# Chosen-token attention on one NeuronCore: V's halves exchange banks, evictions and products change places

## The chip, the cores and the metric

The kernel runs on one core of one Trainium2 chip. The metric is the device time of one execution in microseconds (us). Before the change the median of three runs is 853.67 us (853.42 to 857.38).

## What is computed

Two blocks with gates work on x of shape (4, 1024, 256): a cross attention to a short context, then a feed-forward replacement that adds a light and a heavy attention. The light one is local, in windows of 64 tokens. The heavy one sees tokens that a router chose, 128 for the queries and 256 for the keys of each of the 4 batches, and it is this part that the change touches:

```
def heavy_attn(xq, ctx, scores_kv, gamma, Wq, Wkv, Wout, null_kv):
    xq = _rms(xq, gamma)
    ctx = _rms(ctx, gamma)
    q = (xq @ Wq.T).reshape(b, -1, H, DH).transpose(0, 2, 1, 3)
    kv = (ctx @ Wkv.T).reshape(b, -1, H, 2 * DH).transpose(0, 2, 1, 3)
    k, v = (kv[..., :DH], kv[..., DH:])
    v = v * scores_kv[:, None, :, None]
    ...
    k = jnp.concatenate([nk, k], axis=2)
    v = jnp.concatenate([nv, v], axis=2)
    sim = jnp.einsum('bhid,bhjd->bhij', q, k) * SCALE
    attn = jax.nn.softmax(sim, axis=-1)
    o = jnp.einsum('bhij,bhjd->bhid', attn, v)
    o = o.transpose(0, 2, 1, 3).reshape(b, -1, H * DH)
    return o @ Wout.T
out = out.at[br, iq].set(heavy)
```

There are 8 heads of width 64 (H, DH), so Q, K and V have 512 columns; one null key and one null value are put in front of the 256 chosen ones (nk, nv). The rows that come out replace the null row at the 128 query tokens of their batch.

## The kernel before, in words

The program is written engine by engine, with semaphores. Cross attention comes first, windowed attention with the router second, and the chosen tokens last, in `chosen_attention` (L1473 to L1785): the last 95 us or so, all four batches one after the other, in an order written out by hand for each engine. Each engine has its own queue and works it off in order; a wait at its head holds all behind it.

One batch n goes through these steps. GpSimd (POOL) normalises the gathered rows (`normalise`, L1548, L1550); TensorE (PE) turns them into PSUM banks 4 and 5 (`turn`, L1536); VectorE (DVE) scales them by gamma into `xT` (`scale_turned`, L1522). PE multiplies Q into bank 6 (L1684) and K's two halves into banks 4 and 5 (L1689); ScalarE (ACT) evicts them to `QT` (L1571) and `KT` (L1574). PE multiplies V's two halves, 128 tokens each, into the two banks of `v_banks` (L1700), and DVE copies them to `V` (L1616), which is kept for two batches. PE scores (L1712 for the null key, L1716); DVE takes the maxima (`maxima`, L1621, L1625), and shifts the null scores (L1627); ACT takes the exponentials with their sums (`weigh`: eight at L1580, the null's at L1585 between the two halves). DVE multiplies by the reciprocal of the sums (`normalise`, L1635 to L1643). PE turns the probabilities in four groups of four transposes through banks 4 and 5 (`turn_probs`, L1728) and the null's (`turn_null`, L1735); ACT evicts groups 0 and 2 (L1589) and the null's (L1593), DVE groups 1 and 3 (L1647). PE multiplies by V into bank 6 (L1766) and adds the null value (L1770); DVE copies that to `OT` (L1665); PE projects (L1779); DVE adds the gathered rows (L1671), and POOL scatters them to the output (L1563).

The batches overlap by one: while batch b's probabilities are turned and multiplied, batch b + 1 is scored and weighed, and batch b + 2 is turned and multiplied by the weights. So in round b of the loops PE does: null and first two groups of b, scores of b + 1, last two groups and value products of b, transposes of b + 2, projection of b, then Q, K and V of b + 2. Before the loop, Q, K and V of batch 0, the transposes of batch 1, the scores of batch 0, and Q, K and V of batch 1 stand in a row. Batch numbers start at 0, so batch 3 is the last and has no next one to overlap with: its probabilities are turned after the projection of batch 2.

The semaphores that count: `v_made` (one for each half of V that DVE copied), `kt_made` and `q_made` (ACT's evictions), `probs_made` (DVE's products, one per group), `even_made` and `odd_made` (evicted groups of ACT and of DVE).

Of the kernel before, what the change touches and what calls it, by code (L numbers as in the profile page):

```python
# [11 lines left out]
ACT = mybir.ActivationFunctionType  # L12
# [42 lines left out]
def flat(ap):  # L55
    return ap.rearrange("p a b -> p (a b)")
# [1416 lines left out]
def chosen_attention(nc, k, ps, d, sems):  # L1473
# [3 lines left out]
    with ExitStack() as stack:  # L1477
# [6 lines left out]
        mx, sm, rc = s.sb("mx", [P, H]), s.sb("sm", [P, H]), s.sb("rc", [P, H])  # L1484
        pT, p0T, OT = s.sb("pT", [P, H, 2, P]), s.sb("p0T", [H, P]), s.sb("OT", [P, HP * P])
        bank_v, null_ps, p0_ps, bank_o = ps[6], ps[7][:, 0:H], ps[7][0:H, P:2 * P], ps[7][:, C:2 * C]
        v_banks = (ps[6], ps[4])

        def head_bank(h):

# [33 lines left out]
        def turn(pe, n):  # L1524

            if n == 0:
                pe.wait_ge(xn_first, 1)
            else:
                pe.wait_ge(xn_made, n)
            if n == 1:  # L1530

                pe.wait_ge(kt_made, 2)
                pe.wait_ge(v_made, 2)
            for c in range(CC):
                for j in range(3):
                    ins = pe.transpose(ps[4 + c][:, P * j:P * (j + 1)], xn[:, n % 2, j, P * c:P * (c + 1)], ident[:])  # L1536
                ins.then_inc(x_turned, 1)
# [28 lines left out]

        def scalar(act):

            def queries_keys(n):
                act.wait_ge(q_mult, n + 1)  # L1570
                act.activation(QT[:].rearrange("p k n -> p (k n)"), ps[6], ACT.Copy, scale=SCALE).then_inc(q_made, 1)  # L1571
                for i in range(2):
                    act.wait_ge(k_mult, 2 * n + i + 1)
                    act.activation(flat(KT[:, 2 * i:2 * i + 2]), ps[4 + i], ACT.Copy).then_inc(kt_made, 1)  # L1574

            def weigh(b):
                act.wait_ge(max_made, 3 * b + 3)
                for half in range(2):
                    for h in range(4 * half, 4 * half + 4):
                        ins = act.activation(E[:, b % 2, h], head_bank(h), ACT.Exp, bias=mx[:, h:h + 1],  # L1580
                                             accum_out=sm[:, h:h + 1])
                    ins.then_inc(exp_made, 1)
                    if half == 0:
                        act.wait_ge(shifted, b + 1)
                        act.activation(e0[:], e0[:], ACT.Exp).then_inc(null_exp, 1)  # L1585

            def turned(b, g):
                act.wait_ge(p_turned, 4 * b + g + 1)
                act.activation(pT[:, 2 * g:2 * g + 2].rearrange("p h k n -> p (h k n)"), p_bank(g), ACT.Copy).then_inc(even_made, 1)  # L1589

            def null_turned(b):
                act.wait_ge(p0_turned, b + 1)
                act.activation(p0T[:], p0_ps, ACT.Copy).then_inc(p0_made, 1)  # L1593

            queries_keys(0)
            weigh(0)
            queries_keys(1)
            for b in range(B):
                last = b == B - 1
                if not last:  # L1600
                    null_turned(b)
                turned(b, 0)
                turned(b, 2)
                if last:
                    null_turned(b)
                else:
                    weigh(b + 1)
                if b + 2 < B:
                    queries_keys(b + 2)

        def vector(dve):
# [46 lines left out]
            for b in range(B):  # L1658
                last = b == B - 1
                turned(b, 1)  # L1660
                if not last:
                    maxima(b + 1)
                turned(b, 3)
                dve.wait_ge(pv_done, b + 1)
                dve.tensor_copy(OT[:], bank_v).then_inc(oT_made, 1)  # L1665
                if b + 2 < B:
                    scale_turned(dve, b + 2)
                dve.wait_ge(projected, b + 1)
                if b == 0:
                    dve.wait_ge(z_gathered, 16 * B)  # L1670
                dve.scalar_tensor_tensor(out_rows[:, b], bank_o, tg[:, 1:2], Z[:, b], ALU.mult, ALU.add).then_inc(rows_made, 1)  # L1671
                if not last:
                    normalise(b + 1)
                if b + 2 < B:
                    values(b + 2)

        def tensor(pe):
# [14 lines left out]
                        ins.then_inc(k_mult, 1)  # L1692

            def values(n):
                pe.wait_ge(q_made, n + 1)
                for j in range(2):
                    if j == 1:
                        pe.wait_ge(kt_made, 2 * n + 1)
                    for c in range(CC):
                        ins = pe.matmul(v_banks[j], xT[:, c, P * (j + 1):P * (j + 2)], Wkv[:, c, IN:2 * IN],  # L1700
                                        start=(c == 0), stop=(c == CC - 1))
                    ins.then_inc(v_mult, 1)
# [44 lines left out]
            for b in range(B):  # L1747
                last = b == B - 1
                if not last:
                    pe.wait_ge(v_made, 2 * (b + 1) + 2)  # L1750
                    pe.wait_ge(kt_made, 2 * (b + 1) + 2)
                    turn_null(b)
                turn_probs(b, 0)
                turn_probs(b, 1)
                if not last:
                    score(b + 1)
                turn_probs(b, 2)
                turn_probs(b, 3)
                if last:
                    turn_null(b)  # L1760
                for p in range(HP):
                    pe.wait_ge(odd_made if p % 2 else even_made, 2 * b + p // 2 + 1)
                    for kc in range(2):
                        for j in range(2):
                            hh = 2 * p + j
                            pe.matmul(bank_v[DH * j:DH * (j + 1), P * p:P * (p + 1)], V[:, b % 2, kc, DH * hh:DH * (hh + 1)],  # L1766
                                      pT[:, hh, kc], start=(p == 0 and kc == 0), stop=False, skip_group_check=True)
                pe.wait_ge(p0_made, b + 1)
                for p in range(HP):
                    ins = pe.matmul(bank_v[:, P * p:P * (p + 1)], NV[:, P * p:P * (p + 1)], p0T[:], start=False, stop=True,  # L1770
                                    skip_group_check=True)
                ins.then_inc(pv_done, 1)
                if b + 2 < B:
                    turn(pe, b + 2)
                pe.wait_ge(oT_made, b + 1)
                if not last:
                    pe.wait_ge(shifted, b + 2)
                for p in range(HP):
                    ins = pe.matmul(bank_o, OT[:, P * p:P * (p + 1)], Wo[:, p], start=(p == 0), stop=(p == HP - 1))  # L1779
                ins.then_inc(projected, 1)  # L1780
                if b + 2 < B:
                    queries_keys(b + 2)
                    values(b + 2)
# [112 lines left out]
```

## Time and profile before

| | us |
|---|---|
| median of 3 runs | 853.67 |
| lowest, highest | 853.42, 857.38 |
| the profiled execution | 852.01 |
| its span, first to last instruction | 850.2 |
| PE busy | 819.9 (96%) |
| DVE busy | 519.6 (61%) |
| ACT busy | 518.9 (61%) |
| POOL busy | 258.4 (30%) |

The times are of whole executions; the profile is of one of its own, whose span leaves out what lies around the instructions. Busy shares cover the whole program and its three stages. The chain that ended last is followed back from the last instruction: each piece is the work that the next one waited for, or the piece before it on its engine. A timeline gives an engine's instructions in order, repeated ones merged, with the idle time before them and what ended it. Matmuls are pipelined, and one that starts from a wait shows its whole length, where one in a stream adds less.

### The profile page before, as it was taken

The page shows a single profiled execution, that of the slowest core. Times are in us where ns is not written, and L with a number is a line of the kernel's source. Part 1 is how long each engine was busy: PE and PEld are TensorE (multiplying, and loading weights), DVE is VectorE, ACT ScalarE, POOL GpSimd, SP SyncE. Part 2 cuts the span into 40 slices and gives each one's busy share as a digit, 9 for nine tenths or more (in the row PEclk, how much of TensorE's full clock was granted, in tenths as well). Part 3 has the DMA queues.
Part 4 walks back from the last instruction along what each step waited for, and adds up shares of the span by engine and source line. Part 5 has one row for each costly group of instructions (what it writes and reads, how often), then busy time and mean ns, then how long its engine had stood idle before and what let it go on. Part 6 is the DMA issues. An engine that isn't in the chain of part 4 may idle for free.

```text
span 850.2 us, 19933 instructions
## 1 busy us (share of the span) xinstructions
PE 819.9 (96%) x7374; PEld 711.6 (84%) x7374; DVE 519.6 (61%) x1498; ACT 518.9 (61%) x2088; POOL 258.4 (30%) x225
## 2 busy tenths in 40 slices
PE   7999999999999999899999999999999999998995
PEld 5789989998999899778888888888888777886774
DVE  1568876766667677853655356555776747735553
ACT  2588758776885798366764566645664366623331
POOL 1133304331422345103351124301543036643000
PEclk8999999999999999999999999999999999999998
DMA  9710100100000010200011001100011004210000
GB/s 256 251 50 27 39 27 13 37 31 20 25 27 35 14 35 29 75 2 2 27 33 44 1 2 33 45 25 2 8 39 45 14 15 155 64 56 14 7 7 12
DMA packets 31687, 34.93 MB, mean 41 GB/s; under 512 B 4144, under 2 KB 29808, under 8 KB 31600
## 3 DMA queue, kind: packets, MB, share of 16 engines
q1 hardware_dynamic: 29920, 30.80, 11.2%
q0 software_dynamic: 960, 2.62, 1.0%
q8 instruction: 49, 0.80, 0.4%
q10 hardware_dynamic: 720, 0.39, 0.2%
q14 instruction: 38, 0.31, 0.1%
HBM read 16.50 MB, written 13.11 MB: 35 GB/s over the span
## 4 chain that ended last, share of the span: by engine, by line
PE 83%; DVE 9%; ACT 5%; issue 1%; DMA 1%; POOL 0%; SPq 0%
PE psum L1310 15%; PE psum L686 13%; PE psum L650 11%; PE psum L1424 6%; PE psum L1445 4%; PE psum L1344 4%; PE psum L631 4%; PE psum L1455 3%; PE psum L1401 3%; PE psum L582 2%; PE psum L1351 2%; ACT cross_probs L399 2%; PE psum L1700 2%; PE psum L598 2%; PE psum L666 1%; PE psum L1432 1%
## 5 line engine op out<-in xcount | busy, mean ns | idle before, releaser
L399 ACT ACTIVATE cross_probs<-psum,cross_mx 128x77 f32<-128x77 f32 x512 | 160.7, 382 | 39.0 <-DVE cross_mx L481 38.8
L862 POOL TENSOR_TENSOR window_E<-window_E,window_wrc 128x768 f32<-128x768 f32 x64 | 93.6, 1474 | 226.8 <-DVE window_wrc L1223 226.4
L322 POOL TENSOR_TENSOR cross_probs<-cross_probs,cross_rc 128x1232 f32<-128x1232 f32 x32 | 72.1, 2252 | 207.2 <-DVE cross_rc L554 207.2
L399 ACT ACTIVATION_READ_ACCUMULATOR cross_probs<-psum,cross_mx 128x1 f32 x512 | 129.9, 264 | 0.0
L916 ACT ACTIVATE window_E<-psum,window_wmx 128x192 f32<-128x192 f32 x256 | 103.7, 437 | 23.4 <-DVE window_wmx L1172 23.3
L686 PE MATMUL psum<-cross_Uhi,cross_pThi 128*128 128x256 f32 x320 | 93.2, 291 | 2.9 <-DVE cross_pTlo L489 2.8
L686 PE MATMUL psum<-cross_Uhi,cross_pTlo 128*128 128x256 f32 x320 | 90.5, 283 | 0.0
L686 PE MATMUL psum<-cross_Ulo,cross_pThi 128*128 128x256 f32 x320 | 90.5, 283 | 0.0
L686 PEld LDWEIGHTS psum<-cross_Uhi,cross_pThi 128*128 128x128 f32 x320 | 61.1, 191 | 4.7 <-issue 2.9
L1172 DVE TENSOR_REDUCE window_wmx<-psum 128x4 f32<-128x768 f32 x64 | 58.2, 950 | 9.2 <-PE psum L1351 8.5
L1424 PE MATMUL psum<-window_WoT,window_OT 128*128 128x256 f32 x256 | 62.0, 385 | 1.0 <-ACT window_OT L957 1.0
L481 DVE TENSOR_REDUCE cross_mx<-psum 128x6 f32<-128x462 f32 (+1 forms) x96 | 53.2, 576 | 14.5 <-PE psum L650 14.4
L686 PEld LDWEIGHTS psum<-cross_Ulo,cross_pThi 128*128 128x128 f32 x320 | 61.3, 192 | 0.0
L939 ACT ACTIVATE window_wpT<-psum 128x512 f32<-128x512 f32 x64 | 34.7, 593 | 43.6 <-PE psum L1401 43.6
L686 PEld LDWEIGHTS psum<-cross_Uhi,cross_pTlo 128*128 128x128 f32 x320 | 61.2, 191 | 0.0
L916 ACT ACTIVATION_READ_ACCUMULATOR window_E<-psum,window_wmx 128x1 f32 x256 | 57.5, 225 | 0.0
L650 PE MATMUL psum<-cross_Ghi,cross_hThi 128*128 128x462 f32 (+1 forms) x192 | 55.2, 368 | 1.4 <-DVE cross_hTlo L457 1.0
L391 ACT ACTIVATE cross_pThi<-psum 128x512 fp32r<-128x512 f32 (+1 forms) x96 | 45.1, 579 | 17.4 <-PE psum L631 17.4
L650 PE MATMUL psum<-cross_Glo,cross_hThi 128*128 128x462 f32 (+1 forms) x192 | 52.0, 352 | 0.0
L1424 PEld LDWEIGHTS psum<-window_WoT,window_OT 128*128 128x128 f32 x256 | 46.1, 190 | 6.8 <-ACT window_OT L957 1.7
L650 PE MATMUL psum<-cross_Ghi,cross_hTlo 128*128 128x462 f32 (+1 forms) x192 | 51.6, 350 | 0.0
L489 DVE TENSOR_TENSOR cross_pTlo<-psum,cross_pThi 128x512 fp32r<-128x512 f32 (+1 forms) x96 | 51.3, 589 | 0.2 <-ACT cross_pThi L391 0.2
(250 smaller groups left out, 1952.5 us busy)
## 6 DMA issues: line engine op xcount, KB each, us to landing
all_XR<-x SPq DMA_DIRECT2D x4, 1024.0 KB, 13.3
x_rows<-cross_x1b SPq DMA_DIRECT2D x32, 128.0 KB, 1.7
all_XR<-cross_x1b SPq DMA_DIRECT2D x32, 128.0 KB, 2.0
z_rows<-all_XR SPq DMA_DIRECT2D x32, 128.0 KB, 1.7
out<-window_outb SPq DMA_DIRECT2D x32, 128.0 KB, 1.7
window_Wst<-WqkvT SPq DMA_DIRECT2D x1, 1536.0 KB, 6.2
cross_WqT<-xWqT SPq DMA_DIRECT2D x1, 1024.0 KB, 13.9
cross_Wo<-xWo SPq DMA_DIRECT2D x1, 1024.0 KB, 15.1
```

Source lines behind the costliest of these rows:

```text
L322: pool.tensor_tensor(pr, pr, cols(rc[:, t % 2], M), ALU.mult).then_inc(probs_made, 1)
L391: act.activation(pThi[:, 512 * j:512 * j + w], banks_p[j][:, 0:w], ACT.Copy).then_inc(phi_made, 1)
L399: ins = act.activation(probs[:, t % 4, at], banks_s[j][:, M * hd - c0:M * (hd + 1) - c0], ACT.Exp, bias=mx[:, t % 2, hd:hd + 1], accum_out ...
L481: dve.tensor_reduce(mx[:, t % 2, c0 // M:c1 // M], banks_s[j][:, 0:c1 - c0].rearrange("p (h m) -> p h m", m=M), AX_X, ALU.max, negate=True ...
L489: dve.tensor_tensor(pTlo[:, at], banks_p[q][:, 0:w], pThi[:, at].bitcast(F32), ALU.subtract).then_inc(plo_made, 1)
L650: ins = pe.matmul(banks_s[j][:, 0:c1 - c0], hh[:, t % 2, P * c:P * (c + 1)], g[:, c, c0:c1], start=(n == 0), stop=(n == len(passes) - 1))
L686: ins = pe.matmul(bank_o[:, 0:C], pt[:, P * q:P * (q + 1)], uu[:, q], start=(q == 0 and n == 0), stop=(q == KT - 1 and n == 2))
L862: pool.tensor_tensor(e, e, cols(rc[:, t % 2, 4 * g:4 * g + 4], 3 * W), ALU.mult).then_inc(probs_made, 1)
L916: ins = act.activation(E[:, t % 3, h], head_bank(h), ACT.Exp, bias=mx[:, t % 2, h:h + 1], accum_out=sm[:, t % 2, h:h + 1])
L1172: dve.tensor_reduce(mx[:, t % 2].rearrange("p (g i j) -> p g j i", i=2, j=2)[:, g], k["psum"][:, 2 * g:2 * g + 2, 0:6 * W].rearrange("p j ...
L1310: ins = pe.matmul(group_bank(n)[:], lhs, rhs, start=(q == 0), stop=(q == len(passes) - 1))
L1424: ins = pe.matmul(bank_o[:, 0:C], OT[:, P * p:P * (p + 1)], WoT[:, p], start=(p == 0), stop=(p == HP - 1))
```

## The change

V's halves exchange banks: the first goes to bank 4 and the second to bank 6 (`v_banks`), and each waits for what was evicted from its own bank. What PE does next then waits for the first half's copy alone: the transposes of batch 1 (`turn`) and the null transpose of each round. The wait for the second half's copy moves to the front of the value products. On ACT, the evictions of batch 1's Q and K no longer stand behind batch 0's exponentials: Q's is ahead of them, K's first half between their halves, K's second half behind. On DVE, the last batch's sums and products (`normalise(3)`) go ahead of the rows of batch 2.

```diff
-        v_banks = (ps[6], ps[4])
+        v_banks = (ps[4], ps[6])
...
             if n == 1:

                 pe.wait_ge(kt_made, 2)
-                pe.wait_ge(v_made, 2)
+                pe.wait_ge(v_made, 1)
...
                     if half == 0:
                         act.wait_ge(shifted, b + 1)
                         act.activation(e0[:], e0[:], ACT.Exp).then_inc(null_exp, 1)
+                        if b == 0:
+                            keys(1, 0)
...
             queries_keys(0)
+            queries(1)
             weigh(0)
-            queries_keys(1)
+            keys(1, 1)
...
                 if b + 2 < B:
                     scale_turned(dve, b + 2)
+                if b == B - 2:
+                    normalise(b + 1)
                 dve.wait_ge(projected, b + 1)
...
-                if not last:
+                if b < B - 2:
                     normalise(b + 1)
...
             def values(n):
-                pe.wait_ge(q_made, n + 1)
+                pe.wait_ge(kt_made, 2 * n + 1)
                 for j in range(2):
                     if j == 1:
-                        pe.wait_ge(kt_made, 2 * n + 1)
+                        pe.wait_ge(q_made, n + 1)
...
                 if not last:
-                    pe.wait_ge(v_made, 2 * (b + 1) + 2)
+                    pe.wait_ge(v_made, 2 * (b + 1) + 1)
                     pe.wait_ge(kt_made, 2 * (b + 1) + 2)
                     turn_null(b)
...
                 if last:
                     turn_null(b)
+                if not last:
+                    pe.wait_ge(v_made, 2 * (b + 1) + 2)
                 for p in range(HP):
```

`queries` and `keys` are the two parts of the old `queries_keys` of ACT, which now calls them. Since lines were added, L1571 stays, L1574 becomes L1575, L1580 L1586, L1616 L1625, L1643 L1652, L1671 L1682, L1700 L1711, L1735 L1746 and so on.

On ACT, from the evictions of batch 0's Q and K on, before the change (QT and KT are Q and K, E the exponentials, e the null's, p0T the turned null probabilities):

```order
L1571 ACTIVATE chosen_QT<-psum 128x512 [waits chosen_q_mult]
L1574 ACTIVATE chosen_KT<-psum 128x512 [waits chosen_k_mult] x2
L1580 ACTIVATE chosen_E,chosen_sm<-psum,chosen_mx 128x256 [waits chosen_max_made]
L1580 ACTIVATE chosen_E,chosen_sm<-psum,chosen_mx 128x256 x3
L1585 ACTIVATE chosen_e<-chosen_e 128x8 [waits chosen_shifted]
L1580 ACTIVATE chosen_E,chosen_sm<-psum,chosen_mx 128x256 x4
L1571 ACTIVATE chosen_QT<-psum 128x512 [waits chosen_q_mult]
L1574 ACTIVATE chosen_KT<-psum 128x512 [waits chosen_k_mult] x2
L1593 ACTIVATE chosen_p0T<-psum 8x128 [waits chosen_p0_turned]
```

and with it:

```order
L1571 ACTIVATE chosen_QT<-psum 128x512 [waits chosen_q_mult]
L1575 ACTIVATE chosen_KT<-psum 128x512 [waits chosen_k_mult] x2
L1571 ACTIVATE chosen_QT<-psum 128x512 [waits chosen_q_mult]
L1586 ACTIVATE chosen_E,chosen_sm<-psum,chosen_mx 128x256 [waits chosen_max_made]
L1586 ACTIVATE chosen_E,chosen_sm<-psum,chosen_mx 128x256 x3
L1591 ACTIVATE chosen_e<-chosen_e 128x8 [waits chosen_shifted]
L1575 ACTIVATE chosen_KT<-psum 128x512 [waits chosen_k_mult]
L1586 ACTIVATE chosen_E,chosen_sm<-psum,chosen_mx 128x256 x4
L1575 ACTIVATE chosen_KT<-psum 128x512 [waits chosen_k_mult]
L1601 ACTIVATE chosen_p0T<-psum 8x128 [waits chosen_p0_turned]
```

Batch 1's Q moved ahead of batch 0's exponentials, K's first half between their halves; K's second half stays behind them.

On DVE, from the copy of batch 2's OT on, before the change (out_rows are the rows, sm the sums, rc their reciprocals, pT the turned probabilities):

```order
L1665 COPY chosen_OT<-psum 128x512 [waits chosen_pv_done]
L1671 SCALAR_TENSOR_TENSOR chosen_out_rows<-psum,all_tg,chosen_Z 128x256 [waits chosen_projected]
L1635 TENSOR_TENSOR chosen_sm<-chosen_sm,chosen_e 128x4 [waits chosen_exp_made,chosen_null_exp]
L1637 RECIPROCAL chosen_rc<-chosen_sm 128x4 [waits chosen_sum_made]
L1643 TENSOR_TENSOR chosen_E<-chosen_E,chosen_rc 128x512 [waits chosen_sum_made]
...
L1643 TENSOR_TENSOR chosen_E<-chosen_E,chosen_rc 128x512 x2
L1647 COPY chosen_pT<-psum 128x512 [waits chosen_p_turned] x2
```

and with it:

```order
L1674 COPY chosen_OT<-psum 128x512 [waits chosen_pv_done]
L1644 TENSOR_TENSOR chosen_sm<-chosen_sm,chosen_e 128x4 [waits chosen_exp_made,chosen_null_exp]
L1646 RECIPROCAL chosen_rc<-chosen_sm 128x4 [waits chosen_sum_made]
L1652 TENSOR_TENSOR chosen_E<-chosen_E,chosen_rc 128x512 [waits chosen_sum_made]
...
L1652 TENSOR_TENSOR chosen_E<-chosen_E,chosen_rc 128x512 x2
L1682 SCALAR_TENSOR_TENSOR chosen_out_rows<-psum,all_tg,chosen_Z 128x256 [waits chosen_projected]
L1656 COPY chosen_pT<-psum 128x512 [waits chosen_p_turned] x2
```

The rows, which wait for PE's projection, moved behind the products, which wait for ACT alone.

On PE, V of a batch and the null transpose that follows it (batch 3's V, round 2), before the change:

```order
L1689 MATMUL psum<-chosen_xT,chosen_Wkv 128x256 x8
L1700 MATMUL psum<-chosen_Wkv,chosen_xT 128x512 [waits chosen_q_made]
L1700 MATMUL psum<-chosen_Wkv,chosen_xT 128x512
L1700 MATMUL psum<-chosen_Wkv,chosen_xT 128x512 [waits chosen_kt_made]
L1700 MATMUL psum<-chosen_Wkv,chosen_xT 128x512
L1735 MATMUL psum<-all_ident,chosen_e 8x128 [waits chosen_null_made,chosen_rows_made,chosen_kt_made,chosen_v_made]
```

and with it:

```order
L1700 MATMUL psum<-chosen_xT,chosen_Wkv 128x256 x8
L1711 MATMUL psum<-chosen_Wkv,chosen_xT 128x512 [waits chosen_kt_made]
L1711 MATMUL psum<-chosen_Wkv,chosen_xT 128x512
L1711 MATMUL psum<-chosen_Wkv,chosen_xT 128x512 [waits chosen_q_made]
L1711 MATMUL psum<-chosen_Wkv,chosen_xT 128x512
L1746 MATMUL psum<-all_ident,chosen_e 8x128 [waits chosen_null_made,chosen_rows_made,chosen_kt_made,chosen_v_made]
```

The instructions stand in the same order; the two waits changed places, and the last row asks for one copy of V fewer.

## Rows read from the trace of the kernel before

**Rows 1.** Spans and granted clock: core, span, clock as a share.
```profile
core 0: 850.2 us, clock 0.991
```

**Rows 2.** Chain that ended last, around batch 0: start, length, engine, tile, line.
```profile
762.09 3.45 PE psum L1700 x8
...
765.56 0.70 DVE chosen_V L1616
...
766.39 0.85 PE psum L1536 x6
...
771.74 1.93 ACT chosen_E L1580 x8
```

**Rows 3.** PE's timeline, chosen tokens: start, length, instruction, [idle before, releaser].
```profile
771.78 3.62 PE L1689 MATMUL psum<-chosen_xT,chosen_Wkv 128*128 128x256 f32 x16
...
780.61 0.27 PE L1735 MATMUL psum<-all_ident,chosen_e 128*8 128x128 f32 x1 [0.79 <-DVE chosen_V L1616]
...
793.21 3.62 PE L1689 MATMUL psum<-chosen_xT,chosen_Wkv 128*128 128x256 f32 x16
796.67 3.60 PE L1700 MATMUL psum<-chosen_Wkv,chosen_xT 128*128 128x512 f32 x8
801.05 0.27 PE L1735 MATMUL psum<-all_ident,chosen_e 128*8 128x128 f32 x1 [0.79 <-DVE chosen_V L1616]
...
830.47 3.31 PE L1779 MATMUL psum<-chosen_Wo,chosen_OT 128*128 128x256 f32 x8 [0.78 <-DVE chosen_OT L1665]
```

**Rows 4.** Chain that ended last, later rounds and the tail.
```profile
788.81 0.81 PE psum L1536 x6
789.62 1.97 PE psum L1779 x8
...
801.32 0.87 PE psum L1728 x8
...
838.35 0.63 PE psum L1728 x4
838.98 0.11 PE psum L1735
```

**Rows 5.** Stretches: length, busy (count) PE, PEld, DVE, ACT, POOL, PEclk, DMA.
```profile
831.00:834.40 3.40, 2.78 (x7) 1.69 (x5) 0.55 (x2) 0.00 (x0) 0.00 (x0) 0.50 0.00 0
834.40:846.00 11.60, 7.63 (x65) 5.86 (x65) 5.56 (x12) 1.46 (x3) 1.32 (x2) 1.00 0.03 11
```

**Rows 6.** DVE's timeline, chosen tokens.
```profile
763.84 0.69 DVE L1616 COPY chosen_V<-psum 128x512 f32<-128x512 f32 x1 [6.20 <-PE psum L1700]
...
776.11 1.28 DVE L1643 TENSOR_TENSOR chosen_E<-chosen_E,chosen_rc 128x512 f32<-128x512 f32 x2
...
788.85 0.69 DVE L1665 COPY chosen_OT<-psum 128x512 f32<-128x512 f32 x1 [1.83 <-PE psum L1770]
789.46 1.13 DVE L1522 TENSOR_SCALAR chosen_xT<-psum,window_gam 128x384 f32<-128x384 f32 x2
...
798.58 0.69 DVE L1616 COPY chosen_V<-psum 128x512 f32<-128x512 f32 x1 [3.18 <-PE psum L1700]
...
834.22 0.15 DVE L1635 TENSOR_TENSOR chosen_sm<-chosen_sm,chosen_e 128x4 f32<-128x4 f32 x1
...
837.52 0.68 DVE L1647 COPY chosen_pT<-psum 128x512 f32<-128x512 f32 x1
```

**Rows 7.** ACT's timeline, chosen tokens; last, a group by line: busy, mean ns.
```profile
773.64 0.48 ACT L1580 ACTIVATE chosen_E<-psum,chosen_mx 128x256 f32<-128x256 f32 x1
...
775.44 0.63 ACT L1571 ACTIVATE chosen_QT<-psum 128x512 f32<-128x512 f32 x1
775.91 1.13 ACT L1574 ACTIVATE chosen_KT<-psum 128x512 f32<-128x512 f32 x2
...
793.41 0.60 ACT L1571 ACTIVATE chosen_QT<-psum 128x512 f32<-128x512 f32 x1 [3.31 <-PE psum L1684]
...
L889 ACT ACT_TABLE_LOAD x5 | 6.4, 1283 | 0.1
```

More of the change, by code:

```diff
@@ L1567, in scalar, with queries, keys, queries_keys @@
         def scalar(act):
-            def queries_keys(n):
+            def queries(n):
                 act.wait_ge(q_mult, n + 1)
                 act.activation(QT[:].rearrange("p k n -> p (k n)"), ps[6], ACT.Copy, scale=SCALE).then_inc(q_made, 1)
+            def keys(n, i):
+                act.wait_ge(k_mult, 2 * n + i + 1)
+                act.activation(flat(KT[:, 2 * i:2 * i + 2]), ps[4 + i], ACT.Copy).then_inc(kt_made, 1)
+            def queries_keys(n):
+                queries(n)
                 for i in range(2):
-                    act.wait_ge(k_mult, 2 * n + i + 1)
-                    act.activation(flat(KT[:, 2 * i:2 * i + 2]), ps[4 + i], ACT.Copy).then_inc(kt_made, 1)
+                    keys(n, i)
             def weigh(b):
```

## Prediction

> **What bounds the kernel now.** The profiled execution took 852.01 us, its span 850.2 us [rows 1]; the median of the three runs is 853.67, 1.66 above it. I work in the span's time and take the sum off the median. A measurement of this kernel can tell about 0.5% (4.27 us) from no change.
>
> I first read the chain of waits, in order of time, over the last 95 us, where all the edits lie. In most of that stretch it names PE, piece after piece; the interesting places are where it leaves PE. Around batch 0 it does so twice [rows 2]: PE finishes V's second half at 765.53 and waits until 766.39 for DVE to copy that half; and PE's V product of batch 1 waits for ACT, whose eight exponentials, from 771.74 on, stand ahead of Q's eviction at 775.44 [rows 7]. PE's own timeline gives the hole behind V with its releaser [rows 3]: 0.79 us before the null transpose at 780.61, behind batch 1's V, and 0.79 again at 801.05, behind batch 2's (a third like them, behind batch 3's, is 0.78). At the end the chain leaves PE for DVE: after the projection of batch 2 (830.47, 3.32 long) come the adding of rows, the products by the reciprocal and a copy, all on DVE, and PE runs unbroken only from 838.35 on [rows 3, 4, 6]. Last, the stretches by granted clock show one drop in this stage: half of full speed, 1.2 GHz, from 831.0 to 834.4, right behind the 0.78 us that PE stands idle for OT [rows 3, 5].
>
> **The change part by part.** No instruction is added or removed, on any engine or DMA queue; only waits and places change. POOL's instructions, its gathers and its scatters keep their order.
>
> *A, batch 1's transposes no longer wait for V's second copy.* They fill banks 4 and 5; V's first half, now in bank 4, has its copy started at 763.84 [rows 6], 1.69 us before PE asks. Gone: 766.39 − 765.53 = 0.86, and a little more: the six transposes take 0.85 when started from a wait [rows 2] and 0.81 in an unbroken stream [rows 4]. Gain 0.90. What is late next is nothing: DVE's second copy of V ends at 766.26, and its scaling for batch 1 some 1.1 later, while PE scores until 769.0.
>
> *B, Q and K of batch 1 evicted amid the exponentials.* Everything up to the combined maxima, which release the exponentials at 771.74, comes 0.90 earlier: 770.84. But ACT now evicts Q first. In batch 2 Q's eviction starts 0.20 after PE begins K (793.21, 793.41), so here it starts at 771.78 − 0.90 + 0.20 = 771.08, and ACT's next instruction follows 0.47 later, as 775.44 and 775.91 show [rows 3, 7]: 771.55, in place of 771.74. The first half and the small exponential take 1.90 (771.74 to 773.64), so K's eviction starts at 773.45 (its product, half of K's 3.46 after 770.88 and 0.20 more, is ready at 772.81), and the second half starts at 773.92, 0.28 later than before. What a copy between two exponentials costs, no row shows; the spacing 0.47 is the low end, its whole length 0.60 the high end (0.26 more, for two). I take the spacing, since the neighbours in [rows 7] overlap so.
> PE starts V at 770.88 + 3.46 = 774.34 and finds K's first half out at 773.45 + 0.60 + 0.04 = 774.09: no wait. DVE now sets the pace: its last two products (776.11, 1.28 long) end 0.28 later than before, 777.67, and the copy of V's first half starts just under their end, 777.59; that half is ready since 774.34 + 1.91 = 776.25 (796.67 to 798.58 in batch 2 [rows 3, 6]). The copy takes 0.69, the hand-over 0.04, so PE turns the null probabilities at about 778.33 and not at 780.61. A and B together: **2.28 us**, with 0.39 of waiting left behind V. The second copy ends at 778.96, and DVE is next wanted 1.18 after PE's start, at 779.5; the value products, which now wait for that copy, start some 5 us later.
>
> *C, the same hole in batches 2 and 3.* V's first half goes to bank 4, which waits for K's eviction (1.73 after Q's, so over at 795.7; PE needs the bank at 796.67); the second goes to bank 6, whose Q has left by 794.0. When V ends at 800.27, the first copy (798.58 and 0.69 on) is long done, so PE goes straight on: 0.78, plus 0.16, as the null transpose takes 0.27 from a wait [rows 3] and 0.11 in a stream [rows 4]; I count 0.93. Twice is **1.86 us**. DVE's second copy ends at 801.0; its next work comes over a microsecond later.
>
> *D, the last probabilities multiplied ahead of batch 2's rows.* DVE can start at 830.34, 0.61 behind the start of OT's copy (as 788.85 and 789.46 show), and needs 3.30 (834.22 to 837.52 [rows 6]): done at 833.64. Its exponentials were finished before 831.0. PE's projection ends at 833.80 as before, if the clock drop stays where it is, and the rows follow on DVE at 833.82, costing nobody. The first two groups of transposes need no wait: a group is half of 0.87 [rows 4], 0.60 us of it at half clock, so they end at 834.54 and 834.97. Group three waits for ACT's eviction of the first (0.03 + 0.60 + 0.04): 835.21, and as a group begun from a wait takes 0.63 [rows 4], it ends at 835.84. Group four waits for DVE's copy of the second (ready at 835.73, no wait) and ends at 836.28, the null at 836.39. The value products start there and not at 839.09 (838.98 + 0.11): **2.70 us**. From there on all is as before.
>
> Sum: 2.28 + 1.86 + 2.70 = 6.84 us, 0.80%: 845.2 against the profiled 852.01, and **846.8** against the median.
>
> **The clock.** PE ran at half speed for 3.4 us, busy for 2.78 of them [rows 5]. Without that drop the projection, 1.97 at full speed [rows 4], ends at 832.44, and D's groups are ruled by two evictions: ACT's lets group three run from 833.55 to 834.18, DVE's copy, behind the rows, is ready at 834.04 + 0.69 + 0.04 = 834.77, group four ends at 835.40, the null at 835.51. D is then 3.58, the sum 7.72, the time 846.0. If instead the 3.4 us fall wholly on dense work, 1.7 us go back: 6.02, 847.7. I take the drop where it was, because the same idle 0.78 us still stands in front of it.
> The Trainium skill, TensorE: Matmul & The Clock Gate, section "What's actually happening", says that the chip's watch over PE's activity runs freely and doesn't start with the kernel. By that rule the drop could come at another place in each run; one profile can't show whether it does.
>
> **The rivals.**
> *ACT holds B up.* If the copies amid the exponentials cost more than their length, the second half comes later, and DVE with it. The most that fits: PE resumes at 780.61 − 0.90, what A alone gives. The sum is then 0.90 + 1.86 + 2.70 = 5.46: 848.2. Against it: the rows overlap their neighbours. Chance 0.08.
> *A table load on ACT for each change of function.* The trace has such loads, 1.283 us each, at other lines [rows 7]. Two of them around K's eviction would put DVE 2.57 later, PE at 780.9, and the sum at 1.86 + 2.70 − 0.29 = 4.27: 849.4. Against it: at 775.44 a copy follows the exponentials with no load between, and none stands at a line of this stage. Chance 0.01.
> The Trainium skill, ScalarE: Activation LUTs, section "What ACT_TABLE_LOAD costs", puts a switch to another set at 2.66 us with its drain; by that, the sum would be lower by another 2.8 us.
> *The tail runs at 1.2 GHz.* If the drop lasts from the projection of batch 2 to the end, these double: 16 transposes 1.74, null 0.11, value products 1.90 and 1.10, projection 2.01, together 6.86. All the gain is gone: 853.7, no change. For it: the clock does fall there, and hand-overs break up the tail. Against it: the tail before had longer holes and ran at 1.00 again from 834.4 [rows 5]. Chance 0.06.
> *Slower: half clock through a batch's round.* If, in one of the rounds, PE falls to 1.2 GHz at its start (780.61) and stays there until V ends (800.3), its pieces on the chain double: 3.0 before the maxima, 13.2 after them, and under DVE's 3.4 of maxima some 3.1 of PE work outlast them by 2.8. That costs 19 us: 866. It breaks even at 6.84 us of full-speed work done at half, and is slower by over 0.5% from 11.1. For it: the one drop. Against: the holes of 0.86 and 0.79 elsewhere in the stage brought none, and the change removes them. Chance 0.03.
> *The change doesn't do what it says:* a wait I took as satisfied isn't, and B and C reappear at the next wait (DVE's maxima stand on the chain in every batch). That leaves 0.90 + 2.70 = 3.60: 850.1. Chance 0.04.
>
> **How the numbers follow.** The forecast, with the clock's three variants, has 0.78; its own range is 846.0 to 847.7. The ends take in the first rival (848.2) and, both ways, about the 1.7 us by which one execution stood from the median: 844.3 to 849.8. Faster by over 0.5% (under 849.4): forecast and first rival, 0.86. Within: 0.11. Slower: 0.03.
>
> **What would show it.** After the change: no idle before batch 1's transposes and before the null transposes behind V of batches 2 and 3; one of some 0.4 behind V of batch 1, ended by DVE's copy; Q's eviction just ahead of the exponentials and K's in their midst; the last products on DVE under PE's projection; the value products of the last batch some 6.8 us earlier. Wrong would be: exponentials starting after 772, the first null transpose after 779, or half clock on a stretch of dense work.

## Result and the profile after

The change took the median to 841.36 us (839.22 to 844.05, four executions), beside 853.59 us before (853.42 to 857.38, four). The ratio on record is 0.9886, interval 0.9837 to 0.9935; it isn't the quotient of these two medians, which is 0.9857, but the whole interval lies under 1. It is faster, by 12.2 us, where 6.8 were forecast, and the time lies 2.9 us under the range's lower end. The profiled execution took 841.33 us.

Its span and clock, where [rows 1] had 850.2 and 0.991:

```profile
core 0: 839.5 us, clock 0.997
```

PE's timeline from batch 0's K product on (start, length, instruction, idle before with its releaser), the answer to [rows 3]:

```profile
755.59 3.62 PE L1700 MATMUL psum<-chosen_xT,chosen_Wkv 128*128 128x256 f32 x16
...
762.48 0.82 PE L1536 MATMUL psum<-all_ident,chosen_xn 128*128 128x128 f32 x6
...
775.33 0.27 PE L1746 MATMUL psum<-all_ident,chosen_e 128*8 128x128 f32 x1 [0.44 <-DVE chosen_V L1625]
...
794.81 0.27 PE L1746 MATMUL psum<-all_ident,chosen_e 128*8 128x128 f32 x1
...
814.30 0.27 PE L1746 MATMUL psum<-all_ident,chosen_e 128*8 128x128 f32 x1
...
823.28 1.99 PE L1792 MATMUL psum<-chosen_Wo,chosen_OT 128*128 128x256 f32 x8 [0.78 <-DVE chosen_OT L1674]
...
826.49 0.63 PE L1739 MATMUL psum<-all_ident,chosen_E 128*128 128x128 f32 x4 [0.34 <-ACT chosen_pT L1597]
827.67 0.63 PE L1739 MATMUL psum<-all_ident,chosen_E 128*128 128x128 f32 x4 [0.55 <-DVE chosen_pT L1656]
...
828.34 1.97 PE L1779 MATMUL psum<-chosen_pT,chosen_V 128*64 128x128 f32 x32
```

Batch 1's transposes (762.48) and the null transposes of the second and third rounds (794.81, 814.30) start with no idle time; the first null transpose waits 0.44, the hole of "some 0.4" that was forecast. The projection of batch 2 takes 1.99 and not 3.31: the clock didn't fall there.

ACT, around the moved evictions, the answer to [rows 7]:

```profile
768.04 0.60 ACT L1571 ACTIVATE chosen_QT<-psum 128x512 f32<-128x512 f32 x1 [8.19 <-PE psum L1695]
768.53 0.47 ACT L1586 ACTIVATE chosen_E<-psum,chosen_mx 128x256 f32<-128x256 f32 x1
...
770.42 0.61 ACT L1575 ACTIVATE chosen_KT<-psum 128x512 f32<-128x512 f32 x1
770.90 0.51 ACT L1586 ACTIVATE chosen_E<-psum,chosen_mx 128x256 f32<-128x256 f32 x1
```

The instruction behind each copy starts 0.49 and 0.48 us after the copy does, so a copy amid the exponentials costs its spacing, as taken. No table load stands between them.

DVE in the tail, the answer to [rows 6]:

```profile
822.54 0.69 DVE L1674 COPY chosen_OT<-psum 128x512 f32<-128x512 f32 x1 [1.83 <-PE psum L1783]
823.15 0.15 DVE L1644 TENSOR_TENSOR chosen_sm<-chosen_sm,chosen_e 128x4 f32<-128x4 f32 x1
...
826.45 0.48 DVE L1682 SCALAR_TENSOR_TENSOR chosen_out_rows<-psum,all_tg,chosen_Z 128x256 f32<-128x256 f32 x1
826.84 0.68 DVE L1656 COPY chosen_pT<-psum 128x512 f32<-128x512 f32 x1
```

The products start 0.61 behind OT's copy, the rows follow 3.30 later, and with the projection over at 825.3 it is now the rows that hold up the copy behind them.

Where did the rest come from? Only a little of it from the stage of the chosen tokens: from batch 0's K product to the last instruction the profile of before took 91.7 us, and that of the change 83.9, so 7.8 less. That product started at 758.47 before and starts at 755.59 now: 2.88 us lie ahead of any instruction that the change moves. (The other 1.5 us of the 12.2 are the distance of the two profiled executions from their medians.) The stretches of the first 40 us say what the 2.88 are. Before, the K product, then the stretches (length, busy time and count of PE, PEld, DVE, ACT and POOL, granted clock, DMA share, GB/s):

```profile
758.47 3.62 PE L1689 MATMUL psum<-chosen_xT,chosen_Wkv 128*128 128x256 f32 x16
...
10.00:20.00 10.00, 10.00 (x30) 6.82 (x29) 4.06 (x16) 2.99 (x7) 0.00 (x0) 0.74 1.08 309
...
30.00:40.00 10.00, 8.42 (x32) 6.47 (x31) 4.40 (x18) 5.14 (x18) 0.72 (x1) 0.83 0.63 215
```

and after:

```profile
10.00:20.00 10.00, 9.39 (x40) 6.53 (x39) 4.06 (x16) 3.42 (x8) 0.00 (x0) 0.88 1.08 309
...
30.00:40.00 10.00, 8.42 (x42) 6.86 (x41) 4.29 (x13) 6.75 (x32) 0.72 (x1) 1.00 0.64 219
...
820.00:830.00 10.00, 8.22 (x83) 6.72 (x81) 6.24 (x15) 5.25 (x20) 0.97 (x1) 1.00 0.04 13
```

The same work stood longer at 1.2 GHz in the profile before, in the start (0.74 and 0.83 against 0.88 and 1.00) and in the tail ([rows 5] against 1.00). So the first runs ask whether the 2.9 us are the clock's doing (theory 1 there) or the change's (theory 2). The later ones ask why the clock takes less from the change: because much of its toll (the time that it costs) follows holes in the tail, which the change fills (T1), or by luck of the draw in the start (T2).

### The profile page after: what moved, and what is told of

It reads as the page before. It is cut to its first block, busy times and chain, and to the rows that moved or that the text cites. A ratio compares the mean times of both kernels' runs of the same rounds, so it can differ in the third digit from the quotient of the medians.

```text
span 839.5 us, 19936 instructions
## 1 busy us (share of the span) xinstructions
PE 814.8 (97%) x7374; PEld 709.5 (85%) x7374; DVE 519.1 (62%) x1498; ACT 518.8 (62%) x2088; POOL 258.4 (31%) x225
## 4 chain that ended last, share of the span: by engine, by line
PE 83%; DVE 9%; ACT 6%; issue 1%; DMA 1%; POOL 0%; SPq 0%
PE psum L1310 16%; PE psum L686 14%; PE psum L650 11%; PE psum L1424 6%; PE psum L1445 4%; PE psum L1344 4%; PE psum L631 4%; PE psum L1455 3%; PE psum L1401 3%; PE psum L582 2%; PE psum L1351 2%; ACT cross_probs L399 2%; PE psum L598 2%; PE psum L666 1%; PE psum L1432 1%; PE psum L1273 1%
```

## Experiments

All executions named are of one core, and each set of kernels was timed beside the kernel before on the same chip. The first four kernels below made one set, the fillings one at a time and the banks alone the second, the other four the third, on three chips; the kernel before had means of 850.7, 850.6 and 849.2 us there, so times of different sets are compared less surely.

### Both kernels again

No edit.

> The kernel before, unchanged, to see what its executions differ in. The profile of the change shows 7.8 us less from the start of batch 0's K product to the last instruction (83.9 in place of 91.7 us) and 2.9 us less ahead of that, all within the first 40 us, where less of PE's work stood at 1.2 GHz. Theory 1 (the 2.9 us are the clock's doing and not the change's): ratio 1.00, and in this profile the time ahead of batch 0's K product is not always 758.5 us; it follows the length of the half-clock stretches in the first 40 us, which differ from the earlier profile by 1 us or more. The part from that product on is 91.7 us with a drop of the clock in the tail and 90.8 without. Theory 2 (the change itself quickens the start): the time ahead is 758.5 within 0.5 us again, with the same half-clock stretches.

> The change, unchanged, again. Theory 1: the time ahead of batch 0's K product varies between executions as it does for the kernel before; the part from it on is 83.9 us (84.8 with a drop of the clock under the last projection of batch 2), so that the change's own worth is 7 to 8 us and the ratio, over more runs, moves from 0.9886 up towards 0.991. Theory 2: the time ahead is 755.6 within 0.5 us again, and the ratio stays at 0.986 to 0.989.

Measured: the kernel before, 851.5 us (845.86 to 853.57, 12 executions) beside itself at 851.74 (845.89 to 857.49, 29): ratio 1.0001 (0.997 to 1.0032). The change, 841.09 (839.47 to 843.94, 6): ratio 0.9886 (0.9843 to 0.9929) against those 29.

The kernel before spreads over 12 us from one execution to the next, and each execution's time goes with its granted clock: those at 1.000 took 845.86 to 845.94, those at 0.982 857.21 and 857.49. The change at 1.000, in one execution, took 839.47. So the change is worth **6.4 us at full clock**, and the clock takes 4.8 us on the mean of the 29 (850.7) from the kernel before, and 1.9 on the mean of its ten (841.4) from the change. The four executions of before in the first comparison (853.42 and up) were all from the dear half.

This profile of the kernel before had no drop in the start (batch 0's K product at 754.04, not 758.47: theory 1 of these expectations), and a worse tail than the first: 96.9 us from that product to the end, where 91.7 or 90.8 were expected. The second profile of the change tells nothing between the theories: its K product starts at 755.39, and the ratio stayed at 0.9886 and didn't move towards 0.991, both as theory 2 had it. What tells is the kernel before, which without any change started that product 4.4 us earlier.

```profile
754.04 3.62 PE L1689 MATMUL psum<-chosen_xT,chosen_Wkv 128*128 128x256 f32 x16
...
826.04 3.44 PE L1779 MATMUL psum<-chosen_Wo,chosen_OT 128*128 128x256 f32 x8 [0.79 <-DVE chosen_OT L1665]
...
835.28 3.68 PE L1766 MATMUL psum<-chosen_pT,chosen_V 128*64 128x128 f32 x32
...
841.75 3.78 PE L1779 MATMUL psum<-chosen_Wo,chosen_OT 128*128 128x256 f32 x8 [0.78 <-DVE chosen_OT L1665]
```

Value products of 1.97 take 3.68, both projections 3.4 to 3.8: the prediction's rival of a tail at 1.2 GHz, but in the kernel before. The stretch 830 to 846 stands at clock 0.60:

```profile
830.00:846.00 16.00, 12.64 (x65) 9.67 (x65) 5.58 (x14) 1.46 (x3) 0.97 (x1) 0.60 0.02 8
```

Cut finer, there are two drops, one behind the 0.79 of idle for OT, and one from 833.3 on, behind the holes of the last batch:

```profile
826.50:829.80 3.30, 2.98 (x8) 1.82 (x6) 0.28 (x1) 0.04 (x1) 0.00 (x0) 0.50 0.00 0
829.90:833.20 3.30, 1.70 (x12) 1.26 (x12) 3.16 (x10) 0.60 (x1) 0.97 (x1) 1.00 0.11 40
833.30:846.00 12.70, 10.84 (x55) 8.41 (x53) 2.42 (x5) 0.86 (x2) 0.00 (x0) 0.50 0.00 0
```

### Part D alone, and all but part D

```diff
 # only_tail: before.py, and
+                if b == B - 2:
+                    normalise(b + 1)
                 dve.wait_ge(projected, b + 1)
...
-                if not last:
+                if b < B - 2:
                     normalise(b + 1)
```

`no_tail` is the change with these lines taken back.

> The kernel before with part D alone (the last batch's sums and products ahead of batch 2's rows). By the steps of the prediction: 2.7 us less where the clock drops in the tail in both, 3.6 where in neither; from batch 0's K product on 88.2 to 89.0 us in place of 91.7. Rival (the products now delay the rows and these the last copies): less than 1.5 us gained. Time 850 to 851, with some us either way from the start.

> The change without part D: V's banks exchanged and the evictions moved, the products of the last batch behind the rows again. By the steps: A, B and C gain 4.1 us, so from batch 0's K product on 87.4 to 87.6 us (86.7 if the tail shows no drop of the clock). Rival (D is worth less on top of the others than alone): under 86.4.

Measured: D alone 846.06 us (844.55 to 850.0, 10 executions), ratio 0.995 (0.9915 to 0.9984). All but D 845.18 (842.4 to 847.24, 10), ratio 0.993 (0.9901 to 0.9959). The pieces, from the starts of rows in PE's timelines (K0 is batch 0's K product, null 0 to 2 the first three null transposes, PV3 the last batch's value products), for all kernels that were profiled:

| us | K0 to null 0 | null 0 to 1 | null 1 to 2 | null 2 to PV3 | PV3 to end |
|---|---|---|---|---|---|
| before | 22.14 | 20.44 | 20.44 | 17.53 | 11.18 |
| before, again | 22.14 | 20.44 | 20.44 | 18.22 | 15.62 |
| before, start filled | 22.14 | 20.44 | 20.43 | 16.22 | 11.20 |
| before, tail filled | 22.15 | 20.44 | 20.43 | 16.22 | 11.19 |
| D alone | 22.14 | 20.44 | 20.43 | 15.06 | 11.19 |
| B alone | 21.41 | 20.44 | 20.44 | 17.28 | 11.24 |
| A and C | 20.62 | 19.49 | 19.49 | 18.47 | 11.55 |
| all but D | 19.74 | 19.48 | 19.49 | 16.21 | 11.24 |
| the change | 19.74 | 19.48 | 19.49 | 14.04 | 11.16 |

The first three columns don't move between executions; the last two do, with the clock. D is worth 2.17 at full clock (16.21 to 14.04), and 2.5 where the tail drops in both (17.53 to 15.06).

Both runs missed what was expected of them. D alone was put at 850 to 851 us and at 88.2 to 89.0 from batch 0's K product on; it took 846.06, and 89.3 from there. All but D took 86.2 from there, less than the 86.4 that was to show that D is worth less on top of the others. It doesn't show that, since D on top of them is worth 2.17: without a drop the kernel before takes 90.4 from there (its rows with a filling, in the table), and not the 90.8 that was reckoned with.

D's own profile has a drop in the tail still, right behind the 0.78 in which PE waits for OT:

```profile
830.64 3.66 PE L1781 MATMUL psum<-chosen_Wo,chosen_OT 128*128 128x256 f32 x8 [0.78 <-DVE chosen_OT L1665]
...
830.70:834.00 3.30, 3.30 (x8) 2.67 (x9) 3.07 (x8) 0.44 (x2) 0.00 (x0) 0.50 0.00 0
834.10:846.00 11.90, 7.31 (x66) 5.82 (x64) 3.04 (x5) 1.46 (x3) 1.94 (x2) 1.00 0.06 22
```

In all five profiles whose tail drops (both of the kernel before, D alone, B alone, A and C) the first drop begins within 0.8 us of the start of this projection. D doesn't fill the hole in front of it, and the change has that hole still (0.78 before 823.28), with no drop behind it. What D fills are the holes behind the projection; the drop from 833.3 on above comes behind those. The means point the same way, though each is good to some 0.6 us only: over its time at full clock (845.9 less the pieces it gained) D alone stands 3.1 us, all but D 3.4, the kernel before 4.8, the change 1.9. So it isn't shown that D alone takes the tail's drops away; A to C seem to have a share in it.

### The start filled

```diff
-            for _ in range(24):
+            for _ in range(38):
                 pe.transpose(ps[7][:, 0:P], ident[:], ident[:])
...
             turn(0, 0)
+            for _ in range(7):
+                pe.transpose(ps[7][:, 0:P], ident[:], ident[:])
             pe.wait_ge(wo_loaded, 16)
```

> The kernel before with PE kept busy in the first 40 us: 38 instead of 24 transposes of the unit matrix ahead of the first product, and 7 ahead of the first scores, into a free bank. The earlier executions read 845.9 us where the granted clock is 1.000 throughout (the change: 839.4 to 839.5), but medians of 851.7 (841.1), so the clock takes some 5 us from the kernel before and under 2 from the change. Theory T1 (much of what it takes from the kernel before stands in the tail, where PE has holes that the change fills): the start's drops vanish, a drop in the tail stays, median 847 to 849. Theory T2 (all of the difference is the start's, by luck of the draw): no drop anywhere, median 845.7 to 846.5.

> The change with the same filling of the first 40 us. Both theories: median 839.3 to 840.3 and a spread under 2 us, since the change shows hardly any drop in its tail. T1: 7 to 9 us below the other kernel with a filled start; T2: 6.4 below it. If the filling doesn't keep the clock up: the spread stays at 4 us, as for the change (839.2 to 844.1).

Measured: the kernel before with its start filled 846.58 us (845.87 to 850.66, 12 executions), ratio 0.9958 (0.9925 to 0.9991); half of the executions at 845.9 to 846.0, the others above, up to 850.66 at clock 0.990. The change with its start filled 839.58 (839.49 to 840.47, 6), ratio 0.987 (0.9824 to 0.9917).

The change becomes steady to 1 us; the kernel before doesn't, since its tail still drops in some executions. The median of 846.58 lies just between what the two theories gave, and the means (847.4 and 839.7, 7.7 apart) say more: 6.4 of work, and some 1.3 of clock that only the kernel before pays.

### The tail filled

```diff
                 if b + 2 < B:
                     turn(pe, b + 2)
+                else:
+                    for _ in range(5):
+                        pe.transpose(ps[4][:, 0:P], ident[:], ident[:])
                 pe.wait_ge(oT_made, b + 1)
...
+                if last:
+                    for _ in range(11):
+                        pe.transpose(ps[4][:, 0:P], ident[:], ident[:])
                 turn_probs(b, 0)
```

> The kernel before with PE's two holes in the tail filled with transposes of the unit matrix into bank 4, which nobody reads: 5 while it waits for OT of batch 2, 11 while DVE adds the rows and multiplies the last probabilities. Nothing else moves. T1: no drop of the clock in the tail; from batch 0's K product on 90.1 to 90.6 us in place of 91.7; the median 1.5 to 3 us under the kernel before. T2, or holes too small to matter: the drop stays, ratio 1.00. If the transposes delay the real groups: up to 1 us slower than the former.

The edit also puts 5 transposes ahead of the last projection, which the text on record doesn't name.

Measured: 847.61 us (845.75 to 850.54, 12 executions), beside 850.2 (845.72 to 857.37, 29): ratio 0.9976 (0.9947 to 1.0005); means 847.8 and 850.6. The profile's tail stands at full clock:

```profile
820.00:830.00 10.00, 9.42 (x84) 7.52 (x80) 5.94 (x12) 4.45 (x18) 0.97 (x1) 1.00 0.00 0
830.00:840.00 10.00, 7.78 (x68) 5.96 (x66) 4.09 (x10) 1.47 (x3) 0.26 (x1) 1.00 0.05 15
```

The medians alone don't settle it (the interval reaches 1.0005). But the dear half is gone: nothing above 850.54, where the kernel before had 14 of 29 above that. What is left over the 845.9 of full clock, 1.9 us on the mean, is what the change has left over its 839.5. By that both pay the start alone, which the next run bears out.

With the fillings of start and tail together:

> The kernel before with both fillings, of the first 40 us and of the tail's two holes. T1, as it stands now (what the clock takes is made up of drops in the start and of drops in the tail, each behind a hole of PE): no drop at all, 845.7 to 846.3 in nearly every execution, so 6.4 us above the change with a filled start (839.6). Rival (drops come wherever, filled or not): the executions still spread over 3 us and the median stands at 847 or more.

Measured: 845.88 us (845.7 to 846.96, 10 executions), ratio 0.9961 (0.9936 to 0.9986). Its tail:

```profile
825.87 0.77 PE L1782 MATMUL psum<-all_ident 128*128 128x128 f32 x5
826.73 1.99 PE L1787 MATMUL psum<-chosen_Wo,chosen_OT 128*128 128x256 f32 x8
828.56 1.36 PE L1757 MATMUL psum<-all_ident 128*128 128x128 f32 x11
...
833.96 1.97 PE L1771 MATMUL psum<-chosen_pT,chosen_V 128*64 128x128 f32 x32
```

With the holes of start and tail filled, the kernel before is steady to 1.3 us, at its full-clock time, and 6.3 us above the change with its start filled. So the drops of start and tail come behind PE's holes there, and filling the holes with work of no use takes them away. "No drop at all" was expected, and that isn't quite so: the profiled execution, which is the slowest of the ten (846.96), fell to half clock once in the windowed attention, far from both fillings, and its span is 1.1 us longer than the 844.1 of full clock:

```profile
516.80:520.20 3.40, 3.40 (x51) 3.06 (x50) 2.50 (x5) 0.17 (x1) 3.09 (x3) 0.50 0.00 0
```

PE's last hole ahead of it, 0.53 us, ended at 514.08; other profiles of the kernel before have that hole too, and no drop there.

The same filling of the tail in the change without D:

> The change without part D, and the tail's two holes filled with transposes nobody reads. At full clock A to C are worth 4.3, so 841.6 us; without filling the median was 845.2. T1: only the start's drops are left, which took 1.9 us on the mean from the change and from the kernel before with a filled tail: median 843 to 843.8. Rival (D's holes don't matter once A to C are in): 844.8 to 845.6.

Measured: 841.9 us (841.43 to 844.63, 8 executions), ratio 0.9934 (0.9909 to 0.996), where the unfilled one read 845.18. The tail's holes matter with A to C in place too. The gain, 3.3 us, is more than expected, but the two were timed on different chips, where the means of the kernel before lay 1.5 us apart and the ratios to it are 0.9934 and 0.993; how much of the 3.3 is the filling's isn't shown.

### Banks alone, evictions alone

`only_banks` is the kernel before with the edits of `v_banks`, `turn`, `values` and the waits of PE's loop; `only_evict` that with the edits of `scalar(act)` alone. Both diffs are part of the one shown with the change.

> The kernel before with V's banks exchanged and the waits that go with it (A and C), the evictions on ACT and the tail as before. By the steps of the prediction: batch 1's transposes 0.90 earlier; V of batch 1 then starts once K's first half is out, 0.5 later than Q's eviction allowed, and its null transpose comes 1.7 us earlier; batches 2 and 3 gain 1.86. Together 3.5: from batch 0's K product on 88.2 us with a drop in the tail, 86.6 without. Rival (the exchange gains nothing in batch 1 without the moved evictions, since K's eviction stands behind Q's): 2.8 gained, 88.9 or 87.3.

> The kernel before with B alone: batch 1's Q evicted ahead of batch 0's exponentials, K's halves amid and behind them; V's banks and their waits as before. By the steps: the exponentials start 0.7 later than before (Q's eviction now ends ahead of them and the transposes are still late), their second half 1.2 later; V of batch 1 needs no wait on ACT, and both its copies follow the products. From batch 0's K product to the first null transpose 21.2 us in place of 22.14 (with the banks alone 20.62 was read, with both 19.74). Rounds 0 and 1 stay at 20.44 each. Rival (the exponentials' delay eats it all): 22.0 or more.

Measured: A and C 847.63 us (842.53 to 854.0, 10 executions), ratio 0.9964 (0.9924 to 1.0004); the execution at clock 1.000 took 842.53, 3.2 below the kernel before at that clock (845.72). B alone 849.48 (845.18 to 852.53, 10), ratio 0.9993 (0.9967 to 1.002); at clock 1.000 845.18 and 845.27, 0.5 below the lowest beside it. In the table, the stretch to the first null transpose is 20.62 with the banks alone and 21.41 with the evictions alone, 1.52 and 0.73 shorter, and 2.40 with both. With the banks alone V of batch 1 waits for K's eviction, as expected:

```profile
773.86 3.70 PE L1700 MATMUL psum<-chosen_Wkv,chosen_xT 128*128 128x512 f32 x8 [1.22 <-ACT chosen_KT L1574]
```

Forecast were 1.7 and 0.9 for the two alone; both fell short by 0.2, and neither rival came in.

### Rows behind the first copy

```diff
                 turned(b, 1)
+                if last:
+                    dve.scalar_tensor_tensor(out_rows[:, b - 1], ...)
                 if not last:
                     maxima(b + 1)
...
-                dve.scalar_tensor_tensor(out_rows[:, b], ...)
+                if b != B - 2:
+                    dve.scalar_tensor_tensor(out_rows[:, b], ...)
```

> The change with the first 40 us filled, and batch 2's rows moved once more on DVE: behind the first copy of the last batch's turned probabilities, which the chain shows waiting 0.40 us for them. From the third null transpose to the last value products 13.6 us in place of 14.04; median 839.0 to 839.4. Rival (ACT's copy or the last products end later than the rows anyway): 14.0, 839.5.

Measured: 840.2 us (839.07 to 840.39, 6 executions), ratio 0.9898 (0.9867 to 0.993). From the third null transpose to the last value products 13.65 us, as expected, and the lowest time, 839.07, is 0.4 below the lowest of the change with its start filled. The median, put at 839.0 to 839.4, doesn't show it: 0.4 us is less than the clock still moves. The change with its start filled (839.58) is the lowest median of all, and steadier than the change (839.49 to 840.47 against 839.22 to 844.05).

## Why the prediction was wrong

**Parts A to D** held. A and B: 2.28 forecast, 2.40 measured (22.14 to 19.74), with DVE's copy behind the products as what ends the last wait. C: twice 0.93, measured 0.96 and 0.95. D with no drop in either kernel: 3.58 less the 1.35 by which the drop had lengthened the projection of the kernel before (3.32 to 1.97), so 2.23; measured 2.18 (16.22 to 14.04). Together 6.5 us from the profiles at full clock and 6.4 from the times at 1.000, where the sum gave 6.37. Costs that the trace did not show were taken right: the copies amid exponentials at their spacing, and no table load. The Trainium skill, ScalarE: Activation LUTs, section "Table sets: the hidden batching unit", says that copy stands in every set; the rows around 770.42 agree.

**What failed is the step that put the sum on the median**, and with it the range: "both ways, about the 1.7 us by which one execution stood from the median". The kernel before has no one time to which a sum can be added: its executions run from 845.7 to 857.5 us with the clock, and the three that were shown came from the upper half. Two things follow, in numbers. The base was high: 853.6 against means of 850.7, 850.6 and 849.2 over three sets of 29, 29 and 27 executions, some 3 us; that part of the miss says nothing about the change. And "I take the drop where it was, because the same idle 0.78 us still stands in front of it" treated the clock's share as given. That hole does still stand there, but no drop came behind it: the tail's drops cost the kernel before 2.8 us on the mean (850.6 to 847.8 when only the tail is filled), and the change no longer pays that. 6.4 + 2.8 and some 3 make the 12.2 that was measured. Which of the change's parts keep the clock up isn't settled: D fills the holes behind the projection, and its own profile dropped all the same.

**The step was at hand.** The prediction reckoned with the clock in the last stage only. The first 40 us of the same profile stood at 0.74 and 0.83 in two stretches of 10 us, and the span without any drop, as measured later, is 844.1, not 850.2. A sum taken off the time at full clock, with a range for the clock on top, would have held the time.

**The rivals.** ACT didn't hold B up, no table load came, no wait came back (the holes of B and C are gone in the table), and while PE still had work, no stretch of the change's tail fell to half clock in its two profiles, nor any of its rounds. The tail at 1.2 GHz did occur, in the kernel before. That the drop's place could differ from run to run was drawn from the Trainium skill (TensorE: Matmul & The Clock Gate, "What's actually happening"); the runs agree: one kernel dropped in the start and from 831.0 to 834.4 in one profile, and in another not in the start at all but in the tail, from 826.4 to 829.8 and again from 833.3 on. The inference drawn from it was too weak: it was priced only for the change's tail, and not for the base.

Left open: no run shows why a hole brings a drop in one execution and not in the next. The hole for OT of batch 2 had one behind it in five of the eleven profiles that have it; the holes earlier in the stage (0.72 to 0.88 us in the kernel before) had none in any. The start's toll (1.9 us on the mean for both kernels) is equal within what 10 and 12 executions can tell, no better. And whether the first four executions of the kernel before, none under 853.42, were a mere draw isn't shown: of the 97 later ones 15 stood that high.

## What to carry to other kernels

Before adding a sum to a median, look at the granted clock of every stretch of the profile, not only of the stage in question, and ask what the same program takes at 1.000: that is the time that an argument from waits moves, and the clock's toll comes on top as a spread. A hole on TensorE can be dearer than its length, since a drop of the clock may follow it (here one of 0.78 us, and then a projection of 3.3 in place of 2.0); work of no use in such a hole can pay, and a change that closes holes can pay twice, as this one did with 6.4 us of waiting and some 2.8 of clock. And where an order written by hand is changed, intervals between fixed instructions repeat to 0.01 us from one execution to another, so they show each part's worth when total times spread by 12, as long as no drop falls into them.

## What the runs showed of the hardware that was not expected

TensorE's clock made the executions of one unchanged one-core kernel differ by 1.4% (845.7 to 857.5 us). A program at 1.2 GHz in its tail took 15.62 us from the last value products to the end in place of 11.2. Twenty-one transposes that nobody reads, in three places of the tail, and 21 more in the first 40 us brought ten executions within 1.3 us of one another. The clock fell behind holes on TensorE as short as 0.78 us, but not behind all of them; and one drop came in the middle of the program (516.8 to 520.2), 2.7 us behind a hole of 0.53.
